# A two-layer graph network on one core: source nodes sorted by a permuted key, with another cut of the one-hot expansion

## The diff under test

In the source stage the sort key is the node number with its low ten bits turned by three: the key 128 j + p of a block of 1,024 nodes stands for node 8 p + j. Eight neighbouring nodes then lie on one partition, and the dense rows of the source stage are moved in runs of 2 KB instead of 512 B. Keys are counted in units of 128. A window still starts at every second unit, but its 244 records lie as twice 122 on the partitions (392 B a packet instead of 784 B), so that the first unit needs only the first half: three one-hot sets of 128 a window instead of four, and nine multiplications instead of twelve. The destination stage keeps its runs of 512 B and four sets a window. In both stages the comparison reads its keys as pairs of equal numbers (innermost step 1 instead of 0), and the starts of a block come by one load of several registers. Before the source stage there are five more VectorE operations for the key, and the counts of records below each unit take 12 steps over 800 units instead of 7 over 400.

```diff
-GROUP = 256; WP = 125; SPAN = 7; GROUPS = 400
+UNIT = (128, 256); PER = (8, 4); WP = 122; SPAN = (12, 7); GROUPS = (800, 400)
 ...
-            return table[STEP * m:STEP * (m + blocks), :].rearrange("(q p t) d -> p q (t d)", p=P, t=2)
+            at = table[STEP * 2 * k:STEP * (2 * k + 2), :]
+            if side == 0:
+                return at.rearrange("(b p t) d -> p b (t d)", b=2, p=P)
+            return at.rearrange("(q p t) d -> p q (t d)", p=P, t=2)
 ...
-                at = [sp.value_load(start_row[side][0:1, Q * m + q:Q * m + q + 1], min_val=0, max_val=E) for q in range(Q)]
+                every = PER[side] // Q
+                starts = start_row[side][0:1, PER[side] * m:PER[side] * (m + 1)]
+                _, at = nc.values_load_multi_w_load_instructions(starts, engines=[mybir.EngineType.SP], min_val=0, max_val=E, ...)
 ...
-                    sp.dma_start(win[g % WRING][0:WP, q, :, :],
-                                 recs[side][bass.ds(at[q], WROWS), :].rearrange("(p a) r -> p a r", a=2)).then_inc(win_in[g % WRING], 16)
+                    rows = recs[side][bass.ds(at[every * q], 2 * WP), :]
+                    sp.dma_start(win[g % WRING][0:WP, 2 * q:2 * q + 2, :],
+                                 rows.rearrange("(a p) r -> p a r", a=2) if side == 0 else rows.rearrange("(p a) r -> p a r", a=2)).then_inc(win_in[g % WRING], 16)
 ...
             dve.wait_ge(s_src, 64)
+            permute(node_i, 7, 3)
             encode()
 ...
-                v.tensor_tensor(rel[k % 2][0:WP, :, :], win[k % WRING][0:WP, :, :, KEY],
-                                base_f[0:WP, Q * m:Q * (m + 1)].unsqueeze(2).to_broadcast([WP, Q, 2]),
-                                ALU.subtract).then_inc(rel_ok, 1)
+                v.tensor_tensor(rel[k % 2][0:WP, :, :].rearrange("p (q a) i -> p q a i", a=2),
+                                win[k % WRING][0:WP, :, KEY].rearrange("p (q a) -> p q a", a=2).unsqueeze(3).to_broadcast([WP, Q, 2, 2]),
+                                base.unsqueeze(2).unsqueeze(3).to_broadcast([WP, Q, 2, 2]), ALU.subtract).then_inc(rel_ok, 1)
 ...
-                v.tensor_tensor(oneh[side][m % 2][0:WP, :, :, :].rearrange("p q a n -> p (q a) n"),
-                                node_of[0:WP, :].unsqueeze(1).to_broadcast([WP, 2 * Q, GROUP]),
-                                rel[k % 2][0:WP, :, :].rearrange("p q a -> p (q a)").unsqueeze(2).to_broadcast([WP, 2 * Q, GROUP]),
-                                ALU.is_equal).then_inc(hot_ok, 1)
+                if side == 0:
+                    v.tensor_tensor(hot[0:WP, :, 0:2, :].rearrange("p q s (n i) -> p q (s n) i", i=2),
+                                    nodes.unsqueeze(1).to_broadcast([WP, Q, P, 2]),
+                                    near[:, :, 0, :].unsqueeze(2).to_broadcast([WP, Q, P, 2]), ALU.is_equal)
+                    v.tensor_tensor(hot[0:WP, :, 2, :].rearrange("p q (n i) -> p q n i", i=2),
+                                    nodes[:, P // 2:P, :].unsqueeze(1).to_broadcast([WP, Q, P // 2, 2]),
+                                    near[:, :, 1, :].unsqueeze(2).to_broadcast([WP, Q, P // 2, 2]), ALU.is_equal).then_inc(hot_ok, 1)
+                else:
+                    v.tensor_tensor(hot[0:WP, :, :, :].rearrange("p q (a t) (n i) -> p (q a) (t n) i", a=2, i=2),
+                                    nodes.unsqueeze(1).to_broadcast([WP, 8, P, 2]),
+                                    rel[k % 2][0:WP, :, :].unsqueeze(2).to_broadcast([WP, 8, P, 2]), ALU.is_equal).then_inc(hot_ok, 1)
 ...
-                    for t in range(2):
-                        to = p_e[k % 2][:, (2 * q + t) * D:(2 * q + t + 1) * D]
-                        for a in range(2):
+                    for t, parts in enumerate((((0, 0),), ((1, 0), (2, 1))) if side == 0 else (((0, 0), (2, 1)), ((1, 0), (3, 1)))):
+                        for j, (s, a) in enumerate(parts):
                             for w in range(3):
-                                last = mm(to, oneh[side][m % 2][:, q, a, P * t:P * (t + 1)], win_words[k % WRING][:, q, a, D * w:D * (w + 1)],
-                                          start=a == 0 and w == 0, stop=a == 1 and w == 2)
+                                last = mm(p_e[k % 2][:, (2 * q + t) * D:(2 * q + t + 1) * D], oneh[side][m % 2][:, q, s, :],
+                                          win_words[k % WRING][:, 2 * q + a, D * w:D * (w + 1)],
+                                          start=j == 0 and w == 0, stop=j == len(parts) - 1 and w == 2)
```

More of the change, by code:

```diff
@@ L29 @@
 STEP = 1024
[L30 to L33, removed]
+UNIT = (128, 256)
+PER = (8, 4)
+Q = 4
+WP = 122
+WROWS = (WP, 2 * WP)
+CONST = (125, 122)
 AHEAD = 2
@@ L36 @@
 KEY = 96
[L37 to L43, removed]
+GROUPS = (800, 400)
+SPAN = (12, 7)
+LAST = (BLOCKS * PER[0], BLOCKS * PER[1])
+PAD = GROUPS[0] * UNIT[0]
+DUMMY = STEP
+ROWS = BLOCKS * STEP + DUMMY
 HALF_E = E // 2
@@ L57 @@
 DST_REC, DST_WIN, DST_HOT, DST_EXP, DST_ADD, DST_PUT = 3, 6, 8, 9, 10, 11
-assert SPARE % 96 == 0 and BLOCKS % 2 == 0 and N <= BLOCKS * STEP <= ROWS and LAST < GROUPS
+assert BLOCKS % 2 == 0 and N <= BLOCKS * STEP and PAD == GROUPS[1] * UNIT[1] and PAD % STEP == 0
 assert HALF_E < 2 ** LOW and LOW_TOP < 255 * 256 and PAD + HIGH_ADD < 2 ** 17
-assert BT * REC <= SPARE // 96 * D
+assert BT * REC <= DUMMY // P * D
 def valid(n):
@@ L105, in build @@
         guard = sb("guard", [1, 2])
[L106 to L113, removed]
+        node_i16 = sb("node_i16", [P, 256], I32)
+        node_of = [sb(f"node_of{s}", [P, 256], BF16) for s in range(2)]
+        base_i = sb("base_i", [P, GROUPS[0]], I32)
+        base_f = [sb(f"base_f{s}", [P, GROUPS[s]]) for s in range(2)]
+        group_of = sb("group_of", [P, GROUPS[0]], F16)
+        span_f = sb("span_f", [P, SPAN[0]])
+        limit_i = sb("limit_i", [1, GROUPS[0]], I32)
+        limit = [sb(f"limit{s}", [1, GROUPS[s]]) for s in range(2)]
+        pad_rec = sb("pad_rec", [P, DUMMY // P * D])
         w1_s = sb("w1_s", [96, HID])
@@ L128, in build @@
         c3 = [sb(f"c3_{s}", [P, D], BF16) for s in range(2)]
+        mask = [sb(f"mask{s}", [P, 1]) for s in range(2)]
         nc3 = sb("nc3", [P, BT, D], BF16)
@@ L160, in build @@
         low_node = sb("low_node", [P, 1])
[L161 to L165, removed]
+        bound = sb("bound", [P, SPAN[0]])
+        bound_u = sb("bound_u", [P, SPAN[0]])
+        signs = sb("signs", [P, SPAN[0]])
+        less = sb("less", [P, SPAN[0] + 1])
+        in_group = sb("in_group", [P, SPAN[0]], F16)
+        above = sb("above", [P, SPAN[0], GROUPS[0]], F16)
         sign_out = sb("sign_out", [P, COLS])
[L167 to L170, removed]
+        over = sb("over", [1, GROUPS[0]])
+        over2 = sb("over2", [1, GROUPS[0]])
+        start_row = [sb(f"start_row{s}", [1, GROUPS[s]], I32) for s in range(2)]
+        start_f = sb("start_f", [1, GROUPS[0]])
         wrong = sb("wrong", [P, 6])
@@ L182, in build @@
         rec = [sb(f"rec{b_}", [P, BT, REC]) for b_ in range(RRING)]
-        win = [sb(f"win{b_}", [P, Q, 2, REC]) for b_ in range(WRING)]
+        win = [sb(f"win{b_}", [P, 8, REC]) for b_ in range(WRING)]
         rest = [sb(f"rest{b_}", [P, BT, D]) for b_ in range(2)]
-        rel = [sb(f"rel{b_}", [P, Q, 2], BF16) for b_ in range(2)]
-        oneh = [[sb(f"oneh{s}_{b_}", [P, Q, 2, GROUP], BF16) for b_ in range(2)] for s in range(2)]
+        rel = [sb(f"rel{b_}", [P, 8, 2], BF16) for b_ in range(2)]
+        oneh = [[sb(f"oneh{s}_{b_}", [P, Q, (3, 4)[s], P], BF16) for b_ in range(2)] for s in range(2)]
         din = [sb(f"din{b_}", [P, 2, BLK]) for b_ in range(2)]
@@ L205, in build @@
         p_e = [p_t, p_u]
-        p_s = [p_t, p_m[1]]
+        p_s = [(p_t, p_u), (p_m[1],)]
         s_w = sem("weights_loaded")
@@ L287, in words, with win_count @@
         def words(tile):
[L288 to L293, removed]
+            return tile[:, :, :].rearrange("p s w -> p (s w)").bitcast(BF16).rearrange("p (s w) -> p s w", w=2 * REC)
+        def win_count(k):
+            return 16 * Q * (k // WRING + 1)
         def delta(k):
@@ L299, in build, with rows_of @@
         rec_words, win_words = [words(t) for t in rec], [words(t) for t in win]
-        def rows_of(table, m, blocks=1):
-            return table[STEP * m:STEP * (m + blocks), :].rearrange("(q p t) d -> p q (t d)", p=P, t=2)
+        def rows_of(table, side, k):
+            at = table[STEP * 2 * k:STEP * (2 * k + 2), :]
+            if side == 0:
+                return at.rearrange("(b p t) d -> p b (t d)", b=2, p=P)
+            return at.rearrange("(q p t) d -> p q (t d)", p=P, t=2)
         def looped_rows(table, m):
@@ L307, in buf_rows, with pair_rows @@
         def buf_rows(tile, b_=0):
[L308 to L313, removed]
+            return tile[:, b_, :].rearrange("p (q r) -> p q r", q=4)
+        def pair_rows(tile, side):
+            if side == 0:
+                return tile[:, :, :]
```

(132 more changed lines are left out.)

2 lines of the change are left out of this document (1 added, 1 removed).

## The computation

```
# x: 100000 x 64, 50000 edges (src, dst; sorted by dst), edge_attr: 50000 x 32
h = relu(layernorm(x))                                   # overwritten by the next layer's output
seg_sum, seg_max, seg_mean = segments of edge_attr by src        # zero where a node has no edge
x = x + (relu(concat([seg_sum, seg_max, seg_mean, u]) @ W1 + b1) @ W2 + b2)
h = relu(layernorm(x))
x = x + relu(segment_sum(h[src], dst) @ W.T + b)
```

## Where the time went without the edit

| what | value |
|---|---|
| median of 3 runs | 1623.17 us (1621.47 to 1625.44) |
| profiled execution | 1619.99 us, span 1618.2 us |
| busy: PE, PEld, DVE, ACT, POOL | 63%, 52%, 79%, 31%, 60% |
| source stage, 300 to 900 us: DMA share | 0.71, at 202 GB/s |
| destination stage, 1050 to 1580 us: DMA share | 0.69, at 198 to 199 GB/s |
| one register load of a window's start (line 383) | median 286 ns, and 147 ns of register arithmetic and 18 ns of check behind it |

### Profiler output for the unedited kernel

How to read it: one execution, slowest core, us unless ns; L and a number is a source line. 1 busy time by engine, 2 the same in 40 slices (tenths; PEclk the granted TensorE clock), 3 DMA queues, 4 the chain that set the end, 5 groups by cost and what they waited for, 6 DMA issues and landing times.

```text
span 1618.2 us, 36018 instructions
## 1 busy us (share of the span) xinstructions
PE 1014.5 (63%) x11586; PEld 840.4 (52%) x11586; DVE 1273.3 (79%) x2686; ACT 508.0 (31%) x1698; POOL 965.7 (60%) x836
## 2 busy tenths in 40 slices
PE   0021018988899999898889733656556655556564
PEld 0010004766777777777777622545455545555454
DVE  8978956898888898888988734677777777777775
ACT  0200004333333333333333214444444344444440
POOL 5100017888878786676661037888878788788830
PEclk9975556698878777887787855676777776776766
DMA  1000012677777777776776633666676766767665
GB/s 38 0 0 0 0 61 55 172 203 204 206 200 205 207 206 199 202 202 200 204 203 193 194 101 102 188 193 198 191 205 198 203 200 195 204 196 203 197 196 174
DMA packets 369172, 262.91 MB, mean 162 GB/s; under 512 B 26511, under 2 KB 356947, under 8 KB 368981
## 3 DMA queue, kind: packets, MB, share of 16 engines
q1 hardware_dynamic: 315668, 201.91, 43.3%
q10 hardware_dynamic: 28224, 39.35, 6.9%
q0 software_dynamic: 25088, 19.32, 5.8%
HBM read 167.96 MB, written 92.51 MB: 161 GB/s over the span
## 4 chain that ended last, share of the span: by engine, by line
SPq 24%; DMA 21%; POOL 14%; issue 11%; PE 7%; DVE 6%; ACT 2%; DVEq 0%; ACTq 0%; POOLq 0%
POOL xa L567 13%; SPq L390 12%; SPq L383 9%; DMA din<-node_table 6%; DMA records<-rec 6%; DMA c_rows<-rows_src 4%; DMA din<-in_x_dram 3%; DVE oneh L1052 2%; SPq L377 2%; PE p_z L1283 2%; PE p_m L1291 2%; PE p_u L1304 1%; SPq L407 1%; PE p_t L1304 1%; DVE feats L1027 1%
## 5 line engine op out<-in xcount | busy, mean ns | idle before, releaser
L555 POOL DMA_INDIRECT xa<-in_edge_attr_dram,gi x392 | 457.7, 1168 | 351.6 <-DVE rn L953 188.1
L567 POOL DMA_INDIRECT xa<-node_table,gi x392 | 478.7, 1221 | 215.8 <-issue 119.2
L1052 DVE TENSOR_TENSOR oneh<-node_of,rel 125x2048 bf16<-125x2048 bf16 x196 | 447.8, 2285 | 1.0
L1304 PEld LDWEIGHTS p_t<-win,oneh 128*128 128x128 bf16 x4704 | 250.2, 127 | 37.5 <-DVE oneh L1052 34.9
L1304 PE MATMUL p_t<-win,oneh 128*128 128x64 bf16 x4704 | 247.9, 232 | 33.9 <-DVE oneh L1052 33.8
L1304 PEld LDWEIGHTS p_u<-win,oneh 128*128 128x128 bf16 x4704 | 215.0, 116 | 7.6 <-DVE oneh L1052 6.1
L1304 PE MATMUL p_u<-win,oneh 128*128 128x64 bf16 x4704 | 213.2, 217 | 5.1 <-DVE oneh L1052 5.1
L1331 PE MATMUL p_g<-ident,hn 128*128 128x128 f32 x196 | 59.3, 399 | 236.1 <-ACT hn L692 236.1
L1291 PE MATMUL p_m<-w_s,hid 128*128 128x64 f32 x784 | 206.2, 414 | 0.0
L692 ACT ACTIVATE hn<-xa,nmr,rstd 128x64 f32<-128x64 f32 x392 | 140.5, 429 | 208.4 <-DVE nmr L1115 208.4
L1291 PEld LDWEIGHTS p_m<-w_s,hid 128*128 128x128 f32 x784 | 190.3, 327 | 13.1 <-issue 2.9
(11 more groups left out here) (228 smaller groups left out, 1101.6 us busy)
## 6 DMA issues: line engine op xcount, KB each, us to landing
win<-records SPq DMA_DIRECT2D x784, 95.7 KB
records<-rec ACTq DMA_DIRECT2D x196, 196.0 KB
node_table<-dout SPq DMA_DIRECT2D x49, 512.0 KB
din<-node_table SPq DMA_DIRECT2D x49, 512.0 KB
out_dram<-dout SPq DMA_DIRECT2D x49, 512.0 KB
din<-in_x_dram SPq DMA_DIRECT2D x48, 512.0 KB
c_rows<-rows_src SPq DMA_DIRECT2D x147, 128.0 KB
xa<-in_edge_attr_dram,gi POOLq DMA_INDIRECT x392
```

Of the source, the lines that this page charges most:

```text
L555: g.indirect_dma_start(out=xa[n % XRING][:, t, 0:FE], out_offset=None, in_=edge_attr, in_offset=bass.IndirectOffsetOnAxis(ap=gi[0][:, BT * ...
L567: g.indirect_dma_start(out=xa[k % XRING][:, t, :], out_offset=None, in_=T, in_offset=bass.IndirectOffsetOnAxis(ap=gi[1][:, BT * n + t:BT * ...
L1052: v.tensor_tensor(oneh[side][m % 2][0:WP, :, :, :].rearrange("p q a n -> p (q a) n"), node_of[0:WP, :].unsqueeze(1).to_broadcast([WP, 2 * ...
L1304: last = mm(to, oneh[side][m % 2][:, q, a, P * t:P * (t + 1)], win_words[k % WRING][:, q, a, D * w:D * (w + 1)], start=a == 0 and w == 0, ...
```

## Expected

It took TensorE's in-order cycle to bound the source stage and GpSimd's gathers the destination stage: 1623 less 70 (source) less 55 (destination) plus 10 (before the stages) gives 1508 us, range 1430 to 1575.

## On the chip

The kernel now needs 69.6% more time.

The kernel after takes 2752.4 us (median of 10 runs, 2750.5 to 2753.5) against 1622.3 us before: 1.696 times as long (95% interval 1.694 to 1.699).

The account below looks back on a forecast made before the run.

Parts of the forecast that it names:

- The step that failed: DMA: dense packets fall from 1,024 to 256 a block, window packets rise from 500 to 976; at 38 ns no loss.
- The named danger: Source stage: window packets of 392 B at twice 48 ns add about 120 us, 1690 in all; slower 0.06.
- TensorE and the source stage: Source stage: 12 of 48 expansions fewer, 0.7 us a block, to about 6.1 us; 70 us over 98 blocks.
- The comparison: VectorE, 2.29 us for 2,048 columns: about half in pairs, three quarters of that in source stage; saves 1.1 to 1.3 us.
- GpSimd in the destination stage: Gathers take 5.0 of 6.17 us a block; half the rest, seemingly held by the comparison, goes: 0.55 us a block, 55 us.
- The register load: SyncE's queue: one register load in place of four saves about 1 us.
- What comes ahead of the stages: Before the stages: the longer counts and the key cost some 10 us.

## Afterwards

### Why the prediction was wrong

- **The main cause.** The change cut a window from 125 to 122 partitions, and 122 has no divisor from 2 to 16 but 2. The window transfers, all on SyncE's queue, then ran on two of the 16 DMA engines instead of five: the trace's packets of 4 B, one for each engine of a transfer as we read them, fell from 10220 with 125 partitions to 7868 with 122 in the kernel before, which is three fewer for each of the 784 windows. In the source stage after the change the window packets took as much time as 1.97 engines have (72,611 of 27.2 ns in the mean, in 1000 us). The queue backed up, an issue of a window took 2.15 us instead of 0.32, and the blocks went from 6.86 to 13.4 us in the source stage and from 6.33 to 11.2 in the destination stage. Setting 120 partitions (15 engines) alone in the changed kernel brought 2752 us to 1454; setting 122 alone in the kernel before took it from 1622 us to 2574.
- **The step that failed** was the one on transfers: packets a block rise from 500 to 976 for the windows and fall from 1,024 to 256 for the dense rows, which at the queue's mean of 38 ns a packet it called no loss. The price was not too low (a packet of 392 B took 25 ns in the median, one of 784 B 38). What failed is that the sum took all packets as spread over 16 engines, while the windows' packets went through two. The profile's DMA share hides this: it is a mean over 16 engines, and 0.37 after the change looks idle while two of them have all they can do. No term of the sum looked at the partition count, though it stood in the diff.
- **The named danger** was dear packets of 392 B in the source stage, for 1690 us in all. It has the right queue and the wrong mechanism: these packets took 25 ns, and the destination stage, with its packets of 784 B as before, lost 477 of the 1120 us.
- **TensorE and the source stage.** The prediction took 12 of 48 expansions away and came to about 6.1 us a block. With 120 partitions the changed kernel issues 339 windows in 500 us, at four a block 5.90 us a block; the kernel before with 120 partitions issues 302, 6.62. From 300 to 800 us TensorE is busy for 93 to 95% of the time in both kernels. So the gain of 0.7 us a block is there, once the transfers let it show, though no run took the expansions away alone. The windows of the changed kernel with 120 partitions, from 300 to 800 us and from 1000 to 1400 us:

```profile
win<-records SPq DMA_DIRECT2D x339, 91.9 KB
```
```profile
win<-records SPq DMA_DIRECT2D x296, 91.9 KB
```
- **The comparison.** Half its time was expected. In the changed kernel (even at 2752 us) the 2,048 columns take 1.22 us instead of 2.29:

```profile
L1095 DVE TENSOR_TENSOR oneh<-node_of,rel x98: 1215/1218/1256, 1661.0 to 2743.4; 122x2048 bf16<-122x2048 bf16 x98
L1088 DVE TENSOR_TENSOR oneh<-node_of,rel x98: 681/684/749, 316.9 to 1603.5; 122x1024 bf16<-122x1024 bf16 x98
```

  The source stage needs a second operation of 0.42 us beside the 0.68, so it went to 1.10 us and not to three quarters of 1.2. The prediction's own words give a saving of 1.14 us a block in the destination stage and 1.43 in the source stage, though it wrote 1.1 to 1.3; 1.07 and 1.18 were measured. The Trainium skill, "VectorE: DVE Perf Modes", section "What auto-detection actually checks", says that two-source operations run at twice the rate when every tensor is 16-bit with a step of 1 or -1. The pairs give the broadcast key that step, and the trace agrees.
- **GpSimd in the destination stage.** The prediction took the comparison to hold its gathers up, expected half of that to go, and came to about 5.6 us a block. The gathers of the changed kernel with 120 partitions take 1042 ns in the mean, with the comparison at 1.22 us; with the comparison at 2.29 us (the kernel before with 120 partitions) they take 1275:

```profile
L567 POOL DMA_INDIRECT xa<-node_table,gi x392 | 499.9, 1275 | 193.6 <-issue 193.6
```
```profile
L581 POOL DMA_INDIRECT xa<-node_table,gi x392 | 408.6, 1042 | 198.2 <-issue 119.2 <-SPq L435 79.0
```

  That changed kernel takes 400 / (296 / 4) = 5.41 us a destination block, against 400 / (247 / 4) = 6.48 in the other. The undisturbed gather is 0.94 us in both. Four gathers of 0.23 us less are 0.93 of the 1.07 us a block. That the comparison holds GpSimd up can be read from the single gathers in the traces. In the kernel before, 87 of the 392 gathers of this stage began while a comparison ran, and every one of them ended 0.81 to 0.83 us after that comparison's end, however long it still had to run; the 228 that met none took 0.94 to 0.95 us. In the changed kernel with 120 partitions the 57 gathers that began with more than 0.13 us of a comparison left also ended 0.81 to 0.83 us after it. A shorter comparison therefore holds a gather for less time. No run changed the comparison alone, so its exact share of the 1.07 us stays open.
- **The register load.** Four loads of 282 ns, with 152 and 18 ns of arithmetic and check behind each, came to 1.8 us a block; the one load takes 0.71 us in the median with 120 partitions. The saving of about 1 us is there, but SyncE's queue is only 4% of the chain once the windows are spread well.
- **What comes ahead of the stages** was put at 10 us. The first window is issued at 300.6 us instead of 279.0, so it was about twice that.
- **The sum without the fault.** With 120 partitions in both kernels the rest of the change takes 1599 us to 1454, 145 us less where 115 were forecast. The source stage gave what was forecast (98 x 0.72 = 71 us against 70), the destination stage twice that (98 x 1.07 = 105 against 55), and what comes ahead cost 20 us instead of 10. That 1454 us lies between the forecast's 1430 and 1575 is in part luck: the destination stage gave 50 us more than its term, the start took 10 us more, and 23 us of the way from 1622 us come from 120 partitions in place of 125.

### What to carry to other kernels

When a change alters the partition count of a transfer, look for its largest divisor up to 16 before anything else: 118 and 122 (divisor 2) cost over 1,200 us here against 119, 120 and 121 (7, 15 and 11). A low mean DMA share (0.37) beside long issues on one queue, also of loads that are themselves well spread, was here the sign of a few overloaded DMA engines. Judge the rest of a change only with that fault taken out: here the same change takes 1.70 times as long as the kernel before with 122 partitions and 0.90 with 120.

### What the runs showed of the hardware that was not expected

- The penalty is not in proportion to the divisor. Going from 15 engines to 7 (119 partitions) cost 30 us (1454 to 1484), going to 2 cost 1,298 us. That fits windows which, over seven engines, still find room: one engine then has 136 window packets of 24 ns in a source block, about 3.3 us by estimate, and the block took 6.1 us.
- A backed-up queue shows as issue time on the engine that issues, and the transfers that suffer need not be the cause: the dense loads, of 128 partitions, took 2.67 us to issue in the median behind the windows of 122 and 0.41 us behind those of 120. What makes an issue wait, no run shows.
- A gather that GpSimd starts during VectorE's comparison waits for the comparison's end: in the kernel before it ended 0.82 us after that end in the median, all 87 within 0.81 to 0.83, where a gather alone takes 0.94 us. The comparison at twice the rate held the gathers in the same way, for a shorter time.
- TensorE's granted clock fell with the work. In the source stage it was 0.79 to 0.83 before and 0.50 to 0.54 after, the lower of its levels (1.2 of 2.4 GHz) for most of the time, and a first-layer matmul went from 802 to 1135 ns in the mean. TensorE had long idle times by then (54% busy from 500 to 900 us, 92% before), and these matmuls are 0% of the chain that ended last.
